# Attention scores spread over the nodes by one selector matmul a tile

### What is the reference?

```python
q = (feat @ Wq + bq).reshape(n, H, D)          # H = 4, D = 32
k = (feat @ Wk + bk).reshape(n, H, D)
v = (feat @ Wv + bv).reshape(n, H, D)
a = jnp.einsum('ehd,ehd->eh', q[src], k[dst]) / jnp.sqrt(jnp.float32(D))
m = jax.ops.segment_max(a, dst, num_segments=n)
ex = jnp.exp(a - m[dst])
denom = jax.ops.segment_sum(ex, dst, num_segments=n)
sa = ex / denom[dst]
msg = v[src] * sa[:, :, None]
agg = jax.ops.segment_sum(msg, dst, num_segments=n).reshape(n, HID)
```

### What was edited?

The two halves of the scores are written interleaved into one bf16 tile, `split`, 32 columns for each head. Four transposes (one a head) turn them into a [32, 4 x 128] PSUM tile, which ScalarE copies to SBUF as `rows`. In each tile, one matmul with 512 columns whose stationary operand is a constant selector, `chosen[:, t, :]`, picks the two rows of tile `t` for every head and adds them to all 128 output rows; it stands where the eight 128-column matmuls stood.

```diff
--- before.py
+++ after.py
@@ -821,8 +821,12 @@
         hot_t = sb("hot_t", [P, 4, GT, P])
         qk = sb("qk", [P, GT, F])
         score = sb("score", [P, 4, GT * H])
-        s_hi = sb("s_hi", [P, 2, GT * H], BF16)
-        s_lo = sb("s_lo", [P, 2, GT * H], BF16)
+        PARTS = 2 * GT * H
+        split = sb("split", [P, 2, H * (PARTS + 2)], BF16)
+        split_at = lambda b, i: split[:, b, :].rearrange("p (h x) -> p h x", h=H)[:, :, 0:PARTS].rearrange("p h (t y) -> p t h y", t=GT)[:, :, :, i]
+        rows = sb("rows", [PARTS, 2, H * P], BF16)
+        chosen = sb("chosen", [PARTS, GT, P], BF16)
+        owner = sb("owner", [PARTS, GT])
         tile_top = sb("tile_top", [P, 2, GT, H])
         old_top = sb("old_top", [P, 2, GT, H])
         new_top = sb("new_top", [P, 2, GT, H])
@@ -835,14 +839,16 @@
         sums = [k.psum[t // 2][:, t % 2 * (HD + R):(t % 2 + 1) * (HD + R)] for t in range(GT)]
         key_rows = k.psum[2][:, :].rearrange("p (t f) -> p t f", t=GT)
         turned = k.psum[3][:, 0:256].bitcast(BF16).rearrange("p (t n) -> p t n", t=GT)
+        flipped = k.psum[3][0:PARTS, 256:512].bitcast(BF16)
         top_rows = k.psum[3][:, 256:256 + GT * H]
         spread = k.banks[:, 4:4 + GT, :]
+        by_tile = lambda flat: flat.rearrange("p (t h) -> p t h", t=GT)
         flat_src = k.rec["src"].rearrange("p t c -> (p t) c")
 
         names = ("hot", "chill", "widen", "weight", "fade", "turned", "key", "spread", "top_row", "turn", "mixed_sum", "tops", "acc",
-                 "score", "below", "reduce", "mix", "away", "clear", "keys")
+                 "score", "below", "reduce", "mix", "away", "clear", "keys", "flip", "rows")
         s_hot, s_chill, s_widen, s_weight, s_fade, s_flat, s_key, s_spread, s_top_row, s_turn, s_product, s_top, s_sum, \
-            s_score, s_below, s_reduce, s_mix, s_away, s_clear, s_keys = (k.sem(f"s_a_{n}") for n in names)
+            s_score, s_below, s_reduce, s_mix, s_away, s_clear, s_keys, s_flip, s_rows = (k.sem(f"s_a_{n}") for n in names)
 
         def placed(c):
 
@@ -914,29 +920,29 @@
                     if g5 >= 4:
                         e.wait_ge(s_top_row, g5 - 3)
                     e.copy(hot_t[:, g5 % 4, :, :], turned).then_inc(s_flat, 1)
+                if g3 is not None:
+                    e.wait_ge(s_flip, g3 + 1)
+                    if g3 >= 2:
+                        e.wait_ge(s_spread, 2 * (g3 - 1))
+                    e.copy(rows[:, g3 % 2, :], flipped).then_inc(s_rows, 1)
 
         def tensor(e):
             e.wait_ge(s_keys, 16)
-            e.wait_ge(s_clear, 1)
+            e.wait_ge(s_clear, 6)
 
             def spreads(g, half):
                 b = g % 2
                 if half == 0:
-                    e.wait_ge(s_score, 4 * (g + 1))
+                    e.wait_ge(s_rows, g + 1)
                     e.wait_ge(s_chill, g + 1)
                 if g >= 1:
                     e.wait_ge(s_reduce, 2 * (g - 1) + half + 1)
                 for t in (2 * half, 2 * half + 1):
-                    e.matmul(spread[:, t, :], cold[:, b, t, :], k.none4[:, :, :].rearrange("p h n -> p (h n)"),
-                             start=True, stop=False, skip_group_check=True)
-                    for h in range(H):
-                        c = t * H + h
-                        for s in (s_hi, s_lo):
-                            i = e.matmul(spread[:, t, h * P:(h + 1) * P], s[:, b, c:c + 1].to_broadcast([P, P]), k.ident_b[:, :],
-                                         start=False, stop=(h == H - 1 and s is s_lo), skip_group_check=True)
+                    e.matmul(spread[:, t, :], cold[:, b, t, :], k.none4[:, :, :].rearrange("p h n -> p (h n)"), start=True, stop=False)
+                    i = e.matmul(spread[:, t, :], chosen[:, t, :], rows[:, b, :], start=False, stop=True)
                 i.then_inc(s_spread, 1)
 
-            for g5, g4, g2, g1 in steps((5, 4, 2, 1)):
+            for g5, g4, g3, g2, g1 in steps((5, 4, 3, 2, 1)):
                 if g4 is not None:
                     at = windows_of(e, win, g4 * GT, GT)
                     e.wait_ge(s_flat, g4 + 1)
@@ -975,13 +981,22 @@
                     for t in range(GT):
                         i = e.matmul(sums[t], hot_f[:, g1 % 2, t, :], mix[:, g1 % 2, t, :], start=True, stop=True)
                     i.then_inc(s_product, 1)
+                if g3 is not None:
+                    e.wait_ge(s_score, 4 * (g3 + 1))
+                    e.wait_ge(s_flat, min(g3 + 3, GROUPS))
+                    for h in range(H):
+                        i = e.transpose(flipped[:, h * P:(h + 1) * P], split[:, g3 % 2, h * PARTS:(h + 1) * PARTS], k.ident_b[:, :])
+                    i.then_inc(s_flip, 1)
 
         def vector(e):
             at = {}
             e.memset(keys[:, W, :], 0.0).then_inc(s_clear, 1)
             e.memset(top[:, :, :], NONE).then_inc(s_clear, 1)
             e.memset(k.acc_flat[:, :], 0.0).then_inc(s_clear, 1)
-            e.wait_ge(s_clear, 3)
+            e.memset(split[:, :, :], 0.0).then_inc(s_clear, 1)
+            e.tensor_reduce(owner[:, :], k.ident[0:PARTS, 0:PARTS].rearrange("p (t y) -> p t y", t=GT), AX, ALU.add).then_inc(s_clear, 1)
+            e.wait_ge(s_clear, 5)
+            e.tensor_copy(chosen[:, :, :], owner[:, :].rearrange("p (t a) -> p t a", a=1).to_broadcast([PARTS, GT, P])).then_inc(s_clear, 1)
 
             def running_top(g, t):
                 if t == 0:
@@ -1041,8 +1056,8 @@
                 if g3 is not None:
                     e.wait_ge(s_score, 4 * g3 + 2)
                     if g3 >= 2:
-                        e.wait_ge(s_spread, 2 * (g3 - 1))
-                    e.tensor_copy(s_hi[:, g3 % 2, :], score[:, g3 % 4, :]).then_inc(s_score, 1)
+                        e.wait_ge(s_flip, g3 - 1)
+                    e.tensor_copy(split_at(g3 % 2, 0), by_tile(score[:, g3 % 4, :])).then_inc(s_score, 1)
                 if g0 is not None:
                     gather_up(g0, 1)
                 if g1 is not None:
@@ -1050,7 +1065,7 @@
                     e.tensor_tensor(drop[:, g1 % 4, :, :], old_top[:, g1 % 2, :, :], new_top[:, g1 % 2, :, :], ALU.subtract).then_inc(s_top, 1)
                 if g3 is not None:
                     e.wait_ge(s_score, 4 * g3 + 3)
-                    e.tensor_tensor(s_lo[:, g3 % 2, :], score[:, g3 % 4, :], s_hi[:, g3 % 2, :], ALU.subtract).then_inc(s_score, 1)
+                    e.tensor_tensor(split_at(g3 % 2, 1), by_tile(score[:, g3 % 4, :]), split_at(g3 % 2, 0), ALU.subtract).then_inc(s_score, 1)
                 if g0 is not None:
                     fade_sum(g0, 2)
                 if g1 is not None:
```

### Where does the old version spend its time?

The page is one execution under the profiler, slowest core; times in us unless marked ns, Lnnn a source line. Parts: engine busy times, 40 slices in busy tenths (PEclk is TensorE's granted clock), DMA queues, the critical chain, the costliest instruction groups (busy, mean ns, idle before and its releaser), DMA issues. The chain is left out here.

```text
span 15181.1 us, 209786 instructions
## 1 busy us (share of the span) xinstructions
PE 8758.4 (58%) x56575; PEld 6712.3 (44%) x56575; DVE 9765.3 (64%) x34050; ACT 2785.4 (18%) x7303; POOL 11177.8 (74%) x11501
## 2 busy tenths in 40 slices
PE   6766667777777776645555555555344444544444
PEld 2212226666666665344444444444333333433334
DVE  8877768887888877866666677777433333433333
ACT  0011114444444443511111111111100000200000
POOL 4777767777777777777777777777677776577776
PEclk8866669999999998855555555555555555655555
DMA  2011122222222223422222222222222222322222
GB/s 85 7 42 50 53 68 69 69 69 69 69 70 69 69 69 89 156 54 58 58 58 58 59 62 62 62 62 61 68 60 60 60 60 69 108 57 56 57 57 66
DMA packets 677229, 988.29 MB, mean 65 GB/s; under 512 B 232313, under 2 KB 475762, under 8 KB 675954
## 3 DMA queue, kind: packets, MB, share of 16 engines
q0 software_dynamic: 392896, 680.65, 17.2%
q1 hardware_dynamic: 283186, 294.20, 6.2%
HBM read 795.17 MB, written 178.86 MB: 64 GB/s over the span
## 5 line engine op out<-in xcount | busy, mean ns | idle before, releaser
L1716 DVE TENSOR_TENSOR acc<-banks,acc 128x128 f32 x3328 | 968.7, 291 | 2742.3 <-PE banks L1674 2379.8
L782 POOL DMA_INDIRECT far_sum_src<-table_h,recs_src x1664 | 1624.3, 976 | 573.5 <-issue 506.8
L782 POOL DMA_INDIRECT far_sum_dst<-table_h,recs_dst x1664 | 1602.7, 963 | 598.8 <-issue 506.8
L662 POOL DMA_INDIRECT rec_dst<-stage_dst_sort,row_dst_sort x1563 | 1565.3, 1001 | 636.5 <-issue 475.0
L782 POOL DMA_INDIRECT far_att<-table_qv,recs_att x1664 | 1622.9, 975 | 525.2 <-issue 506.8
L782 POOL DMA_INDIRECT far_rel_src<-table_xw,recs_rel_src x1664 | 1582.2, 951 | 516.1 <-issue 506.8
L782 POOL DMA_INDIRECT far_rel_dst<-table_xw,recs_rel_dst x1664 | 1578.1, 948 | 517.9 <-issue 506.8
L1539 DVE TENSOR_TENSOR acc<-banks,acc 128x128 f32 x3328 | 968.6, 291 | 1188.0 <-PE banks L1465 1071.1
L1674 PE MATMUL banks<-far_sum_src,hot_sum_src 128*128 128x128 f32 x3328 | 843.2, 434 | 1284.4 <-DVE hot_sum_src L1707 897.0
L1674 PE MATMUL banks<-far_sum_dst,hot_sum_dst 128*128 128x128 f32 x3328 | 847.9, 436 | 1202.4 <-DVE hot_sum_dst L1707 994.2
L877 POOL DMA_INDIRECT rec_src<-moved_att,row_src x1248 | 1241.4, 995 | 397.1 <-issue 380.1
(11 more groups left out here) (331 smaller groups left out, 21232.8 us busy)
## 6 DMA issues: line engine op xcount, KB each, us to landing
table_xw<-xw_rel_tables SPq DMA_DIRECT2D x98, 512.0 KB, 2.7
far_att<-table_qv,recs_att POOLq DMA_INDIRECT x1664
far_rel_dst<-table_xw,recs_rel_dst POOLq DMA_INDIRECT x1664
far_rel_src<-table_xw,recs_rel_src POOLq DMA_INDIRECT x1664
far_sum_src<-table_h,recs_src POOLq DMA_INDIRECT x1664
far_sum_dst<-table_h,recs_dst POOLq DMA_INDIRECT x1664
rec_dst<-stage_dst_sort,row_dst_sort POOLq DMA_INDIRECT x1563
rec_src<-moved_att,row_src POOLq DMA_INDIRECT x1248
```

Source lines behind the costliest of these rows:

```text
L662: e.indirect_dma_start(out=flat_dst, out_offset=bass.IndirectOffsetOnAxis(ap=row["dst"][:, c + i:c + i + 1], axis=0), in_=stage["dst"][:, ...
L782: e.indirect_dma_start(out=self.far[:, g % RING, t, :], out_offset=None, in_=table, in_offset=bass.IndirectOffsetOnAxis(ap=index, axis=0)) ...
L1716: e.tensor_tensor(acc[:, bass.ds(at[t], 1), :], sums[g0 % 4][:, t:t + 1, :], acc[:, bass.ds(at[t], 1), :], ALU.add).then_inc(k.s_sum, 1)
```

### How fast was the old version?

| what | value |
|---|---|
| time, median of 3 | 15209.43 us (15200.89 to 15215.78) |
| the profiled execution: its own time | 15182.89 us |
| its span | 15181.1 us |
| GpSimd (POOL) busy | 11177.8 us, 74% |
| VectorE (DVE) busy | 9765.3 us, 64% |
| TensorE (PE) busy | 8758.4 us, 58% |
| ScalarE (ACT) busy | 2785.4 us, 18% |
| maxima of the attention pass (first and last start) | 2268.1 to 6011.4 us |

### What was expected?

GpSimd was taken to bound the attention pass at 9.02 us a group, so only the drain after the last gather (at most 3 us) could gain, less setup: 15209 less 2, 15207 us, 8 in 10 between 15175 and 15238.

### Did it help?

Slower: a run takes 3.1% more time than it did.

| | before | after |
|---|---|---|
| time, median of 8 | 15205.78 us | 15676.38 us |
| range | 15188.07 to 15215.78 | 15665.01 to 15688.68 |
| ratio, 95% interval | 1 | 1.0312 (1.0300 to 1.0323) |
| span of the profiled execution | 15181.1 us | 15689.7 us |
| maxima of the attention pass, first to last start | 2268.1 to 6011.4 us | 2275.2 to 6521.8 us |

A forecast was written before the change was run, and what follows sets the result against it.

The forecast's parts named there:

- GpSimd sets the pace before, and the trimmed work lies in TensorE's idle time: Attention pass: GpSimd's gathers and scatters fill 9.02 us a group; TensorE's net 0.7 us saved only enlarges idle time.
- ScalarE's added copy and the transposes cost nothing that matters: Attention pass, per group: four transposes add 0.2 us on TensorE; ScalarE's copy adds 0.6 us beside 4.5 of work in 9.
- One more 512-column matmul in place of the eight narrow ones makes 0.44 us a tile, 0.9 us a group less: TensorE's spread in the attention pass: a tile falls from 0.66 us to 0.44, saving 0.9 us a group before the transposes.
- Busier at the low clock, it should rise again: TensorE, attention pass: if less work dropped its clock to 1.2 GHz, being busier there should raise it; slowdown chance 6%.
- Half of the groups at the low clock would still fit: Attention pass: with half of the groups at TensorE's 1.2 GHz, the work would still fit GpSimd's pace.
- The price of the low clock: Attention pass, strongest way to slower: TensorE at 1.2 GHz doubles 5.55 us of work to 11.1 a group; chance 6%.
- The bound of 2.1 us a group, 870 us in all: Attention pass at TensorE's half clock: 11.1 us a group, 2.1 over 9.0, over 416 groups at most +870, 16080 us.
- The chance given, 6%: Chance given to TensorE's clock falling in the attention pass and slowing the kernel, at most to 16080 us.

### Why was the prediction wrong?

The main cause: the selector matmul uses 32 rows of the array, and in this pass such a matmul did not hold TensorE's clock as the 128-row matmuls it replaced had. The granted clock of the pass fell from 0.93 to 0.67, and the loop in which TensorE and VectorE wait for each other, now 10.23 us a group, replaced GpSimd's 9.02 us as what sets the pace. With nothing changed but the selector and its input widened to 128 partitions by zeros, the kernel took 15234.82 us beside 15260.09 for the kernel before, where the changed kernel had taken 15676.38 beside 15205.78.

Widening the selector also shortened the time from one matmul's start to the next, from 0.32 to 0.22 us, so that run alone does not show which of the two brought the clock back. Two others tell them apart. With the 32-row selector kept and each tile's mask matmul, on 128 rows, issued twice, the time was 15244.52 us; with the selector issued twice in its place it was 15703.00, with the same columns and nearly the same time for a tile's three matmuls (0.84 and 0.86 us). In all, the pass was slow in the three kernels in which the mask matmul was the only 128-row one of a tile's spread (selector on 32 rows, on 64, and on 32 issued twice), and kept GpSimd's pace in the five that had more.

- **GpSimd sets the pace before, and the trimmed work lies in TensorE's idle time.** Right. Gathers and scatters with their gaps make 9.02 us, and every variant that kept a clock of 0.76 or more ran at 9.01 to 9.09 us a group: the kernel before with a third of the spread's columns taken out (the low halves of the scores) took 1.0006 of its time.
- **ScalarE's added copy and the transposes cost nothing that matters.** Right. With them in place, and the eight narrow matmuls put back, the time was 15252.33 us, ratio 0.9996.
- **One more 512-column matmul in place of the eight narrow ones makes 0.44 us a tile, 0.9 us a group less.** Wrong in size. Beside the 128-row mask matmul, the 32-row selector matmul starts 0.32 us after it, and the next matmul 0.32 us after that: a tile's spread took 0.64 us at full clock, against 0.66 before, so less than 0.1 us a group was saved. On 128 rows the same spread took 0.43 us, as forecast. This term did not decide the time: with the mask matmul issued twice the wider spacing was still there, and a group took 9.02 us. The Trainium skill's page "TensorE: Matmul & The Clock Gate", section "Why this matters for your kernels", puts a single 32-row matmul at the same time as a 128-row one; the durations, 384 and 379 ns, agree, and the starts beside 128-row matmuls do not follow them.
- **"Busier at the low clock, it should rise again."** This is the step that failed: it put the effect of the new work on the clock at nothing. The clock rose, but late and only for a third of the time: a mean of 0.67 is a third at full and two thirds at half. In each step it fell in the idle time before the sums (the products of mask and `mix`), and TensorE, busy from then on, stayed at half for the sums (2.20 us against 1.19), the transposes and the key rows (2.08 against 1.15). Being busy was not enough: with the selector issued twice TensorE was busy 98.6% of the pass, and the clock was 0.70 and fell without any idle time. The Trainium skill's page "TensorE: Matmul & The Clock Gate", section "What's actually happening", says that activity releases the throttle, at 1.2 or 2.4 GHz; the windows of 1 us show the two levels, 0.50 and 1.00.
- **Half of the groups at the low clock would still fit.** Right as far as it goes: with the low halves left out the pass had a mean of 0.76, about half of the time at half clock, and took no longer. What failed is that the changed kernel would stay within that.
- **The price of the low clock.** The bound of 2.1 us a group, 870 us in all, doubled all of TensorE's work to 11.1 us and had it wait for nothing. Measured were 8.94 us of work and 1.29 us of waiting for VectorE, so 1.21 us a group more and 471 us in all. The chance given, 6%, was far too low. The clock had been read from one stretch of 9 us, where it was 1.00; over the pass its mean was 0.93, so the kernel before already fell to half clock at times, and its relation pass stood at half.

Still open: why the step settles at 10.23 us. The kernels with the selector on 32 and on 64 rows share it, and in both every step repeats one pattern of the clock, 10.24 us long. With the selector issued twice the mean is 10.26 us, but single steps take 9.7 to 10.5 us, and TensorE hardly waits. With the selector on 128 rows steps of 10.2 us occur too, with faster ones between. That a step locks to the rhythm in which the clock switches fits the first two; no run isolated it. Nor did any run show how the rows of a matmul act on the clock. Open too is the small gain, 0.12 and 0.18%, of the variants with the mask matmul doubled and with the wide selector.

### What carries over to other kernels?

Taking work off an engine that is not the bottleneck is not free if that work held its clock: before removing matmuls, look for a mean granted clock between the two levels, over the whole pass, and price the loop at the lower one with its waits, not only the sum of busy time. When a dense matmul is replaced by one that uses few rows of the array, try it padded to all 128 rows: here the padding did not lengthen the matmul, let its neighbours start sooner and was worth 3% of the kernel. Take the cost of a matmul from the time between starts, not from its duration. A lone matmul issued twice is a cheap probe: if more work makes the kernel faster and the granted clock rises with it, the clock is what was lost.

### What did the runs show of the hardware?

- A 512-column bf16 matmul lasts the same on 32 and 128 rows (384 and 379 ns), but the clock in the pass differs: 0.67 with the selector on 32 or 64 rows, 0.80 on 128.
- At full clock, 512-column matmuls that alternate between 128 rows and 32 or 64 start 0.32 us apart; all on 128 rows, 0.22 us apart.
- TensorE can be busy 98.6% of the time (3449.49 of 3500 us) and be granted 0.70 of its clock, when two of three 512-column matmuls use 32 rows.
- In the changed kernel the clock fell in every step in an idle gap of TensorE of only 1.3 us. The gap alone does not do it: the kernel before kept a clock of 1.00 over one of 1.27 us, and with the selector issued twice the clock fell with no gap at all.
- Losing clock had no price down to 0.76: means of 0.94, 0.93, 0.80 and 0.76 all ran at 9.01 to 9.09 us a group, means of 0.70 and 0.67 at 10.23 to 10.26 us. No run lies between 0.76 and 0.70.
